# Attention chunks: the own row's half of the values is picked by masks before the division, and the projection is one product

**Trace summary.** The page is one execution under the profiler, slowest core; times in us unless marked ns, Lnnn a source line. Parts: engine busy times, 40 slices in busy tenths (PEclk is TensorE's granted clock), DMA queues, the critical chain, the costliest instruction groups (busy, mean ns, idle before and its releaser), DMA issues. The chain is left out here.

```text
span 26185.9 us, 751509 instructions
## 1 busy us (share of the span) xinstructions
PE 25308.6 (97%) x307482; PEld 12071.7 (46%) x307482; DVE 22964.9 (88%) x22333; ACT 22225.9 (85%) x18945; POOL 5844.1 (22%) x6804
## 2 busy tenths in 40 slices
PE   9999999999999999999999999999999999999899
PEld 5555555544434443443444344434434443443455
DVE  7777777799999999999999999999999999999222
ACT  7777777799989999998999899999989998999111
POOL 0000000133323332332333233323323332332000
PEclk9999999999999999999999999999999999999999
DMA  2212211488888888888888888888888888888655
GB/s 35 33 34 34 34 33 34 85 156 156 155 169 155 156 164 159 156 155 169 155 156 155 169 155 156 164 161 156 155 167 155 157 155 168 155 156 158 113 113 99
DMA packets 1550252, 3436.74 MB, mean 131 GB/s; under 512 B 547440, under 2 KB 679152, under 8 KB 1546480
## 3 DMA queue, kind: packets, MB, share of 16 engines
q0 software_dynamic: 805120, 2858.13, 60.3%
q1 hardware_dynamic: 742512, 536.70, 10.2%
HBM read 294.28 MB, written 201.33 MB: 19 GB/s over the span
## 5 line engine op out<-in xcount | busy, mean ns | idle before, releaser
L944 PE MATMUL surf_ps<-surf_u,surf_matf 64*64 64x512 f32 x87040 | 18831.4, 591 | 385.8 <-DVE surf_rest L1165 170.9
L944 PEld LDWEIGHTS surf_ps<-surf_u,surf_matf 64*64 64x64 f32 x87040 | 7131.7, 133 | 11118.3 <-issue 11094.5
L949 PE MATMUL surf_ps<-surf_deriv,surf_matf 64*64 64x512 f32 x54400 | 12051.9, 593 | 0.1
L949 PE MATMUL surf_ps<-surf_rest,surf_matf 64*64 64x512 f32 x32640 | 7232.3, 589 | 3.0 <-DVE surf_deriv L1112 1.9
L1020 ACT ACTIVATE surf_rest<-surf_deriv 128x3072 f32<-128x3072 f32 x1360 | 3767.1, 2770 | 490.9 <-DVE surf_deriv L1123 403.9
L1003 ACT ACTIVATE surf_deriv<-surf_ps 128x2048 f32<-128x2048 f32 (+1 forms) x2718 | 3903.9, 1436 | 262.2 <-PE surf_ps L949 256.3
L949 PEld LDWEIGHTS surf_ps<-surf_deriv,surf_matf 64*64 64x64 f32 x54400 | 3726.0, 133 | 12.7 <-issue 9.2
L1077 POOL DMA_DIRECT2D surf_u<-surf_ds x2720 | 2273.3, 973 | 4820.3 <-DVE surf_ds L1171 4321.3
L1153 DVE SCALAR_TENSOR_TENSOR surf_rest<-surf_deriv 128x2048 f32<-128x2048 f32 x1360 | 3108.3, 2285 | 0.0
L1149 DVE SCALAR_TENSOR_TENSOR surf_rest<-surf_rest,surf_deriv 128x2048 f32<-128x2048 f32 x1360 | 3107.9, 2285 | 0.3
L1105 DVE TENSOR_SCALAR surf_deriv<-surf_deriv 128x1024 f32<-128x1024 f32 (+1 forms) x2722 | 2603.3, 956 | 138.8 <-ACT surf_deriv L1003 132.1
(11 more groups left out here) (107 smaller groups left out, 31020.4 us busy)
## 6 DMA issues: line engine op xcount, KB each, us to landing
surf_rest<-surf_rest POOLq DMA_DIRECT2D x4080, 512.0 KB, 5.9
surf_u<-surf_ds POOLq DMA_DIRECT2D x2720, 258.0 KB, 5.0
att_xin<-in_x SPq DMA_DIRECT2D x2048, 41.2 KB, 2.2
attended<-att_out_rows SPq DMA_DIRECT2D x1024, 64.0 KB, 2.0
surf_u<-attended SPq DMA_DIRECT2D x512, 128.0 KB
chain_us<-flowed SPq DMA_DIRECT2D x512, 128.0 KB, 3.8
chain_xs<-attended SPq DMA_DIRECT2D x512, 128.0 KB, 4.2
out<-chain_outs SPq DMA_DIRECT2D x504, 128.0 KB, 2.8
```

Of the source, the lines that this page charges most:

```text
L944: mm = pe.matmul(dst[out, bank(par, phase, CROSS, t), :], matf[rows, mat, :], u[rows, k, t, off + 2:off + 2 + W], start=(i == 0), stop=(i ...
L949: mm = pe.matmul(dst[out, bank(par, phase, DIAG, t), :], matf[rows, mat, :], field(*fields[i], rows=rows, lo=t * W + off, n=W), start=(i = ...
```

**Starting point.**

| what | value |
|---|---|
| device time, median of three | 26192.92 us |
| the profiled execution's own span | 26185.9 us |
| busy over the span: TensorE, VectorE, ScalarE | 97%, 88%, 85% |
| attention stage, 1500 to 4500 us of the span: TensorE, VectorE, ScalarE busy | 2867.36, 2313.14, 2248.69 us |
| granted TensorE clock there | 1.00 |
| chunks in these 3000 us | 157 (19.1 us each) |

**Computes.**

```python
x = x + depthwise_conv3x3(x, pos_w) + pos_b
shortcut = x                                     # (B, H*W, 16)
win = windows_8x8(x @ color1.T * alpha1 + beta1) # (B*64*64, 64, 16)
q, k, v = heads(win @ qkv_w.T + qkv_b)           # 2 heads of 8
q = q * 8 ** -0.5
out = softmax(q @ k.T) @ v
out = out @ proj_w.T + proj_b
x = shortcut + out
h1 = gelu((x @ color2.T * alpha2 + beta2) @ fc1_w.T + fc1_b)
x = x + h1 @ fc2_w.T + fc2_b
```

**Patch.** A copy on ScalarE takes r = 0 of `ps_o`, multiplied by a column that is 1 in the partitions of row 0 and 0 elsewhere, into `even`. VectorE multiplies r = 1 by the opposite column and adds `even`, into `both`; it does so between steps 5 and 6 of the convolution of a later chunk. The division is then one product of `both` and `rec`, and the projection one product with unmasked weights. `values` waits for `both_kept` in place of `o_done`.

```diff
-        w_proj, w_fc2 = sb("w_proj", [P, 2, P]), sb("w_fc2", [P, RG, P])
+        w_proj, w_fc2 = sb("w_proj", [P, P]), sb("w_fc2", [P, RG, P])
-        vec = sb("vec", [P, 24])
+        vec = sb("vec", [P, 26])
-        q_scale, head_mask = vec[:, 20:22], vec[:, 22:24]
+        q_scale, head_mask, row_mask = vec[:, 20:22], vec[:, 22:24], vec[:, 24:26]
-        o_sb = sb("o", [P, 2, 2, T])
+        even = sb("even", [P, T])
+        both = sb("both", [P, T])
+        o_sb = sb("o", [P, 2, T])
...
@@ TensorE, values
-                    wait(pe, o_done, i)
+                    wait(pe, both_kept, i)
...
@@ TensorE, project
-                for r in range(2):
-                    mm = pe.matmul(ps_m[0], w_proj[:, r, :], o_sb[:, par, r, :], start=(r == 0), stop=(r == 1))
-                mm.then_inc(proj_made, 1)
+                pe.matmul(ps_m[0], w_proj[:, :], o_sb[:, par, :], start=True, stop=True).then_inc(proj_made, 1)
...
@@ ScalarE
+            def keep_even(i):
+                if not there(i):
+                    return
+                act.wait_ge(pv_made, i + 1)
+                wait(act, both_kept, i)
+                act.activation(even[:, :].rearrange("p (w n) -> p w n", n=N), ps_o[:, :, 0, :], ACT.Copy,
+                               scale=row_mask[:, 0:1]).then_inc(even_kept, 1)
...
                 split_v(i + 1, o)
+                keep_even(i - 1)
                 exps(i, par, 0)
                 reciprocals(i - 1)
                 exps(i, par, 1)
...
@@ VectorE
+            def keep_both(i):
+                if not there(i):
+                    return
+                dve.wait_ge(even_kept, i + 1)
+                dve.wait_ge(pv_made, i + 1)
+                wait(dve, o_done, i)
+                dve.scalar_tensor_tensor(out=both[:, :].rearrange("p (w n) -> p w n", n=N), in0=ps_o[:, :, 1, :],
+                                         scalar=row_mask[:, 1:2], in1=even[:, :].rearrange("p (w n) -> p w n", n=N),
+                                         op0=ALU.mult, op1=ALU.add).then_inc(both_kept, 1)
...
                 dve.wait_ge(rec_made, i + 1)
-                dve.wait_ge(pv_made, i + 1)
+                dve.wait_ge(both_kept, i + 1)
                 wait(dve, proj_made, i - 1)
-                for r in range(2):
-                    last = dve.tensor_tensor(o_sb[:, par, r, :].rearrange("p (w n) -> p w n", n=N), ps_o[:, :, r, :],
-                                             rec[:, :].rearrange("p (w n) -> p w n", n=N), ALU.mult)
-                last.then_inc(o_done, 1)
+                dve.tensor_tensor(o_sb[:, par, :], both[:, :], rec[:, :], ALU.mult).then_inc(o_done, 1)
...
-                conv(i + 2, (turn4 + 2) % 4, range(0, 8))
+                conv(i + 2, (turn4 + 2) % 4, range(0, 6))
+                keep_both(i - 1)
+                conv(i + 2, (turn4 + 2) % 4, range(6, 8))
                 divide(i - 1, o)
```

More of the change, by code:

```diff
@@ L92, in attention_stage @@
         den_made, ln_done, rec_made = sem("den_made"), sem("ln_done"), sem("rec_made")
-        pv_made = sem("pv_made")
+        pv_made, even_kept, both_kept = sem("pv_made"), sem("even_kept"), sem("both_kept")
         f1_made, gelu_done = sem("f1_made"), sem("gelu_done")
@@ L188, in _ @@
             pe.wait_ge(w_ready, 1)
-            pe.matmul(ps_mm[:, 0, 4:5], w_proj[:, 0, :], b_qkv[:, 2:3], start=True, stop=False)
-            pe.matmul(ps_mm[:, 0, 4:5], w_proj[:, 1, :], b_qkv[:, 2:3], start=False, stop=True).then_inc(w_made, 1)
+            pe.matmul(ps_mm[:, 0, 4:5], w_proj[:, :], b_qkv[:, 2:3], start=True, stop=True).then_inc(w_made, 1)
             pe.wait_ge(w_ready, 2)
@@ L582, in attention_weights @@
         [np.where(row == r, scale, 0).astype(f).reshape(128, 1) for r in range(2)] +
-        [np.where(head == h, 1, 0).astype(f).reshape(128, 1) for h in range(2)], axis=1).astype(f)
+        [np.where(head == h, 1, 0).astype(f).reshape(128, 1) for h in range(2)] +
+        [np.where(row == r, 1, 0).astype(f).reshape(128, 1) for r in range(2)], axis=1).astype(f)
     fc2 = blocks(np.ascontiguousarray(a["fc2_w"].T)).reshape(WR * HID // 128, 128, 128).transpose(1, 0, 2)
@@ L588, in attention_weights @@
         fc1=blocks(np.ascontiguousarray(a["fc1_w"].T)).reshape(128, 4, 128),
-        proj=np.stack([np.where((row == r)[:, None], blocks(np.ascontiguousarray(a["proj_w"].T)), 0).astype(f) for r in range(2)], axis=1),
+        proj=blocks(np.ascontiguousarray(a["proj_w"].T)),
         fc2=np.ascontiguousarray(fc2),
```

**Outcome.** The edit hardly moved the run time (-0.38%).

The changed kernel took 26084.12 us (median of seven runs, 26056.57 to 26117.33), the kernel before 26177.68 us beside it (seven runs, 26143.86 to 26206.73). The ratio is 0.9962 (95% interval 0.9952 to 0.9971): 0.38% faster. The forecast was 25985 us with a range up to 26080, counted from a median of 26193 us for the kernel before. So the gain is 94 us where the sum had 205, and the time ends 4 us above the range.

The account below looks back on a forecast made before the run. TensorE was taken to pace each attention chunk, with ScalarE's second exponential capping the gain; 0.85 - 0.05 = 0.80 us times 256 = 205 us off 26193 gave 25988 us. It predicted 25985 us, between 25930 and 26080.

Parts of the forecast that it names:

- One projection product less: TensorE at a chunk's end: one of two projection products removed, 0.85 to 0.95 us less, at most 0.86 us usable.
- The masked copy fits ScalarE's 0.82 us gap: ScalarE between the values' split and first exponential: a copy of about 0.77 us fits; 0.05 us delay allowed.
- VectorE's masked sum and product: VectorE: two products become masked sum and one product, about 0.15 us more, uncounted because it idles 23% of the stretch.
- The gain of one chunk times 256: Attention stage: 0.80 us a chunk times 256 chunks gives 205 us off the whole kernel.
- The named way to the other side: ScalarE's copy misses its gap, pushing both exponentials 1.0 us: 0.15 us a chunk lost, 26230 us; chance of slower 0.02.

Follow-up runs that it names:

- the best placed run: Changed kernel with 28 small one-column products added to TensorE's setup, moving the loop's start and end: 25955.62 us, ratio 0.9914 to the kernel before.
- the four executions with the old place: Kernel before, and changed kernel with loop start and later stages back, second projection, or later stages alone back: 26177.68, 26018.58, 26181.02, 26030.42 us.

**Why the prediction was right in direction and twice too large.**

**Main cause of the outcome.** The kernel gained 94 us because TensorE does one projection product less per chunk and that chunk is paced by TensorE: ordinary chunks fell from 19.07 to 18.18 us, 216 us over 244 chunks. It gained no more because the removed products also moved TensorE's instructions against the 16 KB packets in which they are read. At the 11 jumps of TensorE's 20-chunk loop this made a second wait of 2.2 to 2.8 us and then half the clock (with a longer first wait 68 us in all). And it lengthened the untouched convolution chain (46.5 us in the profiled executions): with TensorE's instructions of the later stages alone moved back to their old place the kernel took 26030.4 us, 54 us less, and the chain 1909.9 us instead of 1953.3. With 28 small products added ahead of the loop, which moved the loop to a better place, the same change took 25955.6 us, ratio 0.9914 (0.9898 to 0.9931), without any half clock at the jumps. With the loop of the kernel before moved to the bad place by 56 small products in the setup and nothing else changed, it took 26257.3 us, 78 us more.

**One projection product less is worth 0.85 to 0.95 us a chunk, and the end of ScalarE's exponential, which reads the tile that the next scores write, caps it at 0.86: right.** fc2, the second half of the feed-forward block, starts 0.86 us earlier against the projection, and the scores start 0.06 us behind the exponential's end. With the second product put back and all else kept, the ordinary chunk takes 19.03 us, 0.85 us more than the changed kernel's 18.18, and the ratio to the kernel before is 1.0000 (0.9990 to 1.0009).

**The masked copy fits ScalarE's 0.82 us gap, 0.05 us allowed for: right, and it cost less.** It takes 0.69 us, and the first exponential starts 2.14 us after TensorE's first product of the turned scores (3026.21 - 3024.07), where it was 2.13 before. The 0.05 us was not needed: the ordinary chunk gained 0.89 us, not 0.80.

**VectorE's masked sum and product, some 0.15 us more than the two products of before, count for nothing: right.** The masked sum takes 0.75 us and the product 0.68, and the chunk with both and two projections was not longer than before (19.03 us against 19.07).

**The gain of one chunk times 256, and nothing else: this is the step that failed.** The sum took the plain chunk of the timeline and multiplied its gain by all chunks, and took the rest of the kernel as fixed. Eleven chunks are of another kind. Before the change they had a wait of 0.7 to 1.2 us at the jump of TensorE's loop. That wait was in the trace before the change: from 1500 to 4500 us TensorE's matmuls for the scores waited eight times, 7.0 us in all, for nothing but issue, and eight jumps lie there. After the change each of the eleven took 26.07 us on average instead of 19.85, 6.2 us more. The prediction had no term for it, and none for the convolution chain, which took 46.5 us more though its code wasn't edited. The two took 115 us off what the ordinary chunks gained. That the time still ends only 4 us above the range is owed to the range's 95 us on that side, for which the prediction names no cause of this kind.

**What the jumps' 68 us consist of.** A longer first wait: 0.75 us a jump is left of it even in the best placed run (one wait of 1.4 to 1.9 us; 19.71 - 18.18 us against 19.85 - 19.07 before). That the second projection used to cover this time is inferred from that difference. The second wait, 2.2 to 2.8 us, from the place of the loop's start: with eight small products in the setup, which put the start back, it was gone at all 11 jumps, and with the start of the kernel before moved it was there at all 11. The half clock, 6.8 to 13.7 us long: two jumps of the changed kernel with the same 2.21 us for the second wait and 1.45 and 1.67 us for the first took 24.5 and 27.5 us with 6.8 and 13.7 us of half clock, so it cost about 0.4 us for each us that it lasted, some 4 us of the mean jump.

**The named way to the other side,** a copy that misses ScalarE's gap and pushes both exponentials by 1.0 us, did not happen: the first exponential starts within 0.01 us of its old distance behind that product.

What stays open: why one place of TensorE's chain code gives 1953 us, and others 1901 to 1912. That putting the place back takes some 50 us away is shown by the run with the later stages alone moved back; how the place meets the reads there was not tried. The number of reads does not decide it: the stage has 397 reads of 16 KB in the four executions with the old place, and 410 or 411 in the other four, which took 1881 to 1953 us. Whether the two shortest, 1881 us with 28 small products in the setup and 1884 us with eight, owe that to their place is not shown. Each is one execution, and the second was 44 us ahead of the other runs of its kernel; the kernel before with 56 products in its setup, whose chain code stands in its packet only four instructions from that of the first, took 1909 us. In the two short ones VectorE's and ScalarE's programs also stood as in the changed kernel.

**What to carry to other kernels.**

Multiply by the number of ordinary turns, and look at one turn across the jump of each engine's loop by itself; when an edit takes instructions away from an engine that runs from a long unrolled program, the places of all that follows move, and stages that weren't touched can change by more than a per cent. Where a change that should help gives less than expected, list the turns by length before doubting the price: a few long ones at a fixed distance are a loop's jump. A few throw-away instructions ahead of the loop test it, and in this case they were worth more than the change itself (128 us to its 94).

**What the runs showed of the hardware that was not expected.**

- TensorE's wait at a jump of its loop depended on where the loop stood in the 16 KB packets. With one projection product it was 1.4 to 1.9 us at the best place tried and 3.3 to 4.3 us in two parts at the worst; with two products 0.6 to 1.2 us and 2.7 to 3.8 us.
- Two instruction reads that started within 0.1 us took 2.07 and 1.55 us; those of the attention stage before the change, none of which overlap, took 1.0 us in the median.
- A single wait of up to 1.93 us left the granted clock at 1.00 (2.4 GHz) at all 11 jumps of the best placed run. After single waits of 2.1 to 3.1 us (the two runs with eight products in the setup, which put the loop's start back) it fell to 0.5 (1.2 GHz) at 19 of 22 jumps, and after two waits of 0.6 to 1.8 and 2.0 to 2.8 us with six matmuls between them it fell at all 33, for 3.4 to 13.7 us.
- The chain stage took 1953 us in the changed kernel and 1910 us when 37 products behind the attention stage put TensorE's later instructions back; the medians of the two kernels are 54 us apart.
